# Unused bf16 matmuls in TensorE's waits between and inside the routing stages of a four-layer mixture-of-experts kernel

## The diff under test

A helper issues n matmuls of 128x128 constant weights (`ones`, bf16) with 512 columns of `bias_hi` (bf16) into the second y bank, whose content nobody reads before it is written anew. It is called in five places: 60 times ahead of layers 1, 2 and 3, once the last y of the layer before has been scaled; 10 times in layer 1 ahead of the wait for the mask; 25 times in layers 0 and 1 behind the position counts; and 12 times in layers 0 and 1 behind the index maps. In layer 0 the first call waits until `bias_hi` is made.

```diff
+            def keep_busy(n):
+
+                for _ in range(n):
+                    pe.matmul(y_ps[1][:, 0:512], ones[:, :], bias_hi[:, 0:512], start=True, stop=True)
+
...
                     pe.wait_ge(s_y, F)
+                    keep_busy(60)
                     pe.wait_ge(s_gst, PAIRS_PER_LAYER * (l + 1))
...
+                if l == 1:
+                    keep_busy(10)
                 pe.wait_ge(s_mask, l + 1)
...
                 mm.then_inc(s_pos, 1)
+                if l < 2:
+                    if l == 0:
+                        pe.wait_ge(s_split, 7)
+                    keep_busy(25)
                 if ly.shared:
...
                 mm.then_inc(s_hotu, 1)
+                if l < 2:
+                    keep_busy(12)
                 if ly.shared:
```

## The program it belongs to

```python
x = x + _L0_ffn_ref(_L0_cond_ref(x, fside, fside, L0_w, L0_u, cond), ...)  # 16 experts, top 4, hidden 256
x = x + _L1_ffn_ref(_L1_cond_ref(x, fside, fside, L1_w, L1_u, cond), ...)  # 8 experts, top 2, hidden 256
x = x + _L2_ffn_ref(_L2_cond_ref(x, fside, fside, L2_w, L2_u, cond), ...)  # 16 experts, top 2, hidden 176, 1 shared
x = x + _L3_ffn_ref(_L3_cond_ref(x, fside, fside, L3_w, L3_u, cond), ...)  # 8 experts, top 2, hidden 512, 1 shared

# cond: forward and backward scans of exp(k)*v and exp(k), then
base = sigmoid(r) * (num / maximum(den, 1e-08))
# ffn, with combine the normalised top-k weights of the router:
out = sum over experts e of combine[:, e] * (act(x @ w_gate[e]) * (x @ w_up[e])) @ w_down[e]
```

## Baseline

| what | value |
|---|---|
| median of 3 runs | 821.43 us (817.14 to 826.77) |
| profiled execution | 818.14 us, span 816.4 us |
| TensorE matmul busy | 593.6 us, 73% of the span |
| VectorE, ScalarE, GpSimd busy | 413.7, 320.1, 358.0 us |
| mean granted TensorE clock | 0.922 |

### Its profile

How to read it: one execution, slowest core, us unless ns; L and a number is a source line. 1 busy time by engine, 2 the same in 40 slices (tenths; PEclk the granted TensorE clock), 3 DMA queues, 4 the chain that set the end, 5 groups by cost and what they waited for, 6 DMA issues and landing times.

```text
span 816.4 us, 10317 instructions
## 1 busy us (share of the span) xinstructions
PE 593.6 (73%) x2440; PEld 371.1 (45%) x2452; DVE 413.7 (51%) x851; ACT 320.1 (39%) x758; POOL 358.0 (44%) x282
## 2 busy tenths in 40 slices
PE   0033169999999551787764968889739999999991
PEld 0032135566666351344444535555434656565660
DVE  6997846767677125566643726557126112121221
ACT  4322044655544240565542446665423222222210
POOL 3201047787777403276660325887702302444332
PEclk9999999999999855899995899989958999999996
DMA  7980334665655561587746155766595201232317
GB/s 242 435 247 0 107 107 104 123 126 105 124 105 114 88 202 42 102 221 193 194 54 207 46 157 123 177 152 173 77 340 189 73 26 28 40 53 40 46 21 179
DMA packets 68373, 105.78 MB, mean 130 GB/s; under 512 B 12496, under 2 KB 57136, under 8 KB 67680
## 3 DMA queue, kind: packets, MB, share of 16 engines
q1 hardware_dynamic: 44512, 71.78, 26.5%
q0 software_dynamic: 23808, 33.35, 24.3%
HBM read 73.42 MB, written 31.68 MB: 129 GB/s over the span
## 4 chain that ended last, share of the span: by engine, by line
PE 33%; DMA 8%; DVE 6%; issue 6%; POOL 5%; ACT 4%; SPq 1%; ACTq 0%; POOLq 0%; DVEq 0%
PE ps L669 13%; PE ps L692 6%; PE ps L567 5%; PE ps L584 3%; POOL acc_dram L492 3%; DMA acc_dram<-yb,idx_map 2%; DMA route<-acc_dram 2%; POOL xg L483 2%; DMA xg<-xin_dram,idx_map 2%; DMA route<-in_fsideT 2%; PE ps L650 2%; DVE route L925 2%; PE ps L680 1%; SPq L369 1%; ACT L858 1%
## 5 line engine op out<-in xcount | busy, mean ns | idle before, releaser
L492 POOL DMA_INDIRECT acc_dram<-yb,idx_map x124 | 203.5, 1641 | 214.1 <-ACT yb L886 184.6
L669 PE MATMUL ps<-arena,tT 128*128 x588 | 265.9, 582 | 0.8 <-issue 0.2
L483 POOL DMA_INDIRECT xg<-xin_dram,idx_map x124 | 129.6, 1045 | 74.4 <-DVE idx_map L1142 37.9
L692 PE MATMUL ps<-arena,aT 128*128 (+1 forms) x588 | 155.0, 388 | 0.0
L669 PEld LDWEIGHTS ps<-arena,tT 128*128 128x128 f32 x588 | 108.0, 196 | 79.4 <-issue 70.0
L692 PEld LDWEIGHTS ps<-arena,aT 128*128 128x128 f32 (+1 forms) x588 | 100.2, 191 | 19.7 <-issue 11.4
L925 DVE TENSOR_TENSOR act<-s,ps 128x176 f32<-128x176 f32 (+2 forms) x85 | 39.9, 469 | 127.1 <-ACT s L858 93.0
L858 ACT ACTIVATE s<-ps 128x256 f32<-128x256 f32 (+2 forms) x124 | 50.2, 405 | 134.7 <-PE ps L669 134.6
L886 ACT ACTIVATE yb<-ps,xg 128x256 f32<-128x256 f32 x124 | 58.8, 474 | 92.5 <-PE ps L692 86.9
L650 PE MATMUL ps<-ident,xg 128*128 128x128 f32 x248 | 51.3, 290 | 47.7 <-ACT tT L848 25.9
L650 PEld LDWEIGHTS ps<-ident,xg 128*128 128x128 f32 x248 | 30.9, 145 | 75.9 <-issue 56.6
(11 more groups left out here) (164 smaller groups left out, 693.4 us busy)
## 6 DMA issues: line engine op xcount, KB each, us to landing
arena<-in_w SPq DMA_DIRECT2D x18, 768.0 KB, 5.3
arena<-in_w SPq DMA_DIRECT2D x4, 3072.0 KB, 20.1
arena<-in_w SPq DMA_DIRECT2D x17, 480.0 KB, 5.5
arena<-in_w SPq DMA_DIRECT2D x1, 6144.0 KB, 20.3
xin_dram<-route SPq DMA_DIRECT2D x4, 1024.0 KB, 4.6
acc_dram<-x_sb SPq DMA_DIRECT2D x4, 1024.0 KB, 7.4
x_sb<-acc_dram SPq DMA_DIRECT2D x16, 256.0 KB, 4.6
route<-acc_dram SPq DMA_DIRECT2D x16, 256.0 KB, 5.3
```

The costliest lines, as they stand in the source:

```text
L483: pool.indirect_dma_start(out=xg[:, q, 0:ly.row], out_offset=None, in_=xin_dram[l], in_offset=bass.IndirectOffsetOnAxis(ap=idx_map[:, r:r ...
L492: pool.indirect_dma_start(out=acc_dram[l][q], out_offset=bass.IndirectOffsetOnAxis(ap=idx_map[:, r:r + 1].bitcast(U32), axis=0), in_=yb[:, ...
L669: mm = pe.matmul(to[:, 0:w], tT[:, g % 2, c, :], W[l][:, bass.ds(e, 1), w1_at(c) + o:w1_at(c) + o + w].rearrange("p o n -> p (o n)"), star ...
L692: mm = pe.matmul(y_ps[g % 2][:, 0:D], aT[0:w, g % 2, j, :], W[l][0:w, bass.ds(e, 1), w2_at(j):w2_at(j) + D].rearrange("p o n -> p (o n)"), ...
```

## Expected

TensorE was taken to bound the expert blocks but idle between layers and restart cold. Gains of 2.0, 1.2, 2.0, 1.2 and 1.5 us, about 8 us off 821.4, gave 813.5 us, range 804 to 821 us.

## On the chip

The edit saved 0.54% of the run time.

| | before | after |
|---|---|---|
| median | 821.38 us (20 runs, 814.37 to 830.18) | 817.78 us (20 runs, 811.14 to 823.54) |
| ratio | 1 | 0.9946, 95% interval 0.9922 to 0.9971 |
| profiled execution | 818.14 us, span 816.4 us | 812.90 us, span 811.1 us |
| TensorE matmul busy | 593.6 us (73%) | 655.8 us (81%) |
| mean granted TensorE clock | 0.922 | 0.951 |

The ratio compares fast runs alone and is worth 4.4 us (2.4 to 6.4 us), while the medians are 3.6 us apart. The two profiled executions are 5.2 us apart.

What follows compares the result with a forecast made beforehand.

Steps and rivals of the forecast that it cites:

- layer 1's router matmuls: Second layer's 32 router matmuls, 6.83 us before, would gain up to 3.0 us from a kept-up clock, 2.0 counted.
- the transposes: Transposes at three layer boundaries, held by VectorE's parts, would gain some 0.4 us each, 1.2 us together.
- the shared layers: Two shared layers, where light router matmuls can let the clock drop anyway, would gain 1.5 us together.
- That the fillers start warm and end too early: Ahead of layer 1, 60 warm fillers would last 13.2 us and end 4.4 us ahead of the transposes.
- Had the 60 started cold: Counter-case: 60 cold fillers last 26 us, delay transposes some 8 us at three boundaries, about 845 us; called unlikely.
- The doubt had been named: The 4.4 us wait exceeds the 3.3 us after which the clock fell, so part of the benefit would be lost.
- Layer 0's first block: Layer 0's first expert block would gain 1.7 us plus 0.3 us for its transposes, 2.0 us.
- Layer 1's first block: Layer 1's first expert block would gain about 1.2 us.

## Afterwards

### Why the prediction was right in direction and range, and wrong in where the gain comes from

The forecast was a gain of 8 us, to 813.5 us. The measured ratio is worth a gain of 4.4 us (2.4 to 6.4), and the median is 817.78 us. The direction and the range of 804 to 821 us held, and the size was nearly twice too large. Of the 8 us, 4.7 us were to come with the 60 fillers (the new matmuls) ahead of each of layers 1 to 3: 2.0 us for layer 1's router matmuls, 1.2 us for the transposes, 1.5 us in the shared layers. That is the step that failed. The other 3.2 us were to come from first expert blocks that start warm (at full clock, where cold is half) in layers 0 and 1, and would by themselves have given 818.2 us. That the time still fell into the range owes much to the range's width.

**The main cause.** What is gained goes with the short runs of fillers in the routing of layers 0 and 1. With these alone the kernel took 0.9970 of the time before (0.9942 to 0.9998), some 2.5 us less. The 60 fillers ahead of each layer bring nothing that could be measured by themselves: with them alone the ratio is 1.0024 (0.9987 to 1.0061), a gain of 1.1 us at most, and the three boundaries, from a layer's last y matmul to the next layer's first position matmul, took 91.65 us with the change and 92.00 us before. They end 3.7 to 5.2 us before the transposes can start. The clock is still full through that wait and falls as the transposes run (ahead of layer 2 it was 1.00 from 432.5 to 437.4 us and 0.53 from there to 441.0 us). With 74 in place of 60 the idle rest was 0.9 to 1.5 us, all transposes ran at full clock (2.37 us in place of 3.35 to 3.65), these boundaries took 83.8 us and the kernel 0.9909 of the time before (0.9878 to 0.9940). Some 3 us of that difference at the boundaries are one layer's router matmuls at 6.84 us, of which more below. With the same 264 fillers cut to 8 columns the ratio was 0.9991 (0.9955 to 1.0027), so it is the work and not the instructions that counts.

**That the fillers start warm and end too early: right.** 60 were put at 13.2 us and took 13.12 us; the remaining wait was put at 4.4 us and was 3.68, 5.15 and 4.50 us. The Trainium skill, in "TensorE: Matmul & The Clock Gate", section "Wait — 56ns, not 53.3ns?", has 512-column matmuls starting every 426.7 ns cold and 215.7 ns warm. The trace agrees, with 5.04 us for 12 cold fillers and 13.12 us for 60 warm ones. Had the 60 started cold, the time would have been some 845 us by the prediction's estimate; in no profile did they.

**Layer 1's router matmuls, 2.0 us of the sum: wrong.** They took 6.84 us, as before (6.83). What failed lies in the reading of the kernel before: one trace's 6.83 us was taken for a fixed loss of layer 1. (The 3.84 us that it was compared with are 32 matmuls of 16 columns, in layer 2; layer 3's, of 8 columns as in layer 1, took 3.97 us.) Where the transposes before run cold, wholly or in part, the 32 router matmuls take either 3.7 to 4.1 us or about 6.8 us, and which one changes from execution to execution and from layer to layer. With layer 0's routing fillers alone, so nothing new ahead of layer 1, they took 3.92 us in layer 1 and 6.84 us in layer 3. Over the nine boundaries of three profiles with 60 fillers the slow value came four times, over the twelve of four profiles without them, or with 8 columns each, also four times. Nothing here shows that the 60 remove it. With 74 no boundary of the one profile was slow: 4.64, 3.66 and 3.66 us.

**The transposes, 1.2 us at three boundaries: too large.** They gained 0.82 us in layer 1 and nothing in layers 2 and 3 (3.58 and 3.37 us, before 3.51 and 3.35). The doubt had been named, that the clock may fall just as work starts, but the sum still counted a full 0.4 us at each.

**Layer 0's first block, 2.0 us: right in the change, not sure in each execution.** The second block's up matmuls start 25.05 us behind the position matmul in place of 27.28 us, and the layer is 189.17 us long in place of 191.13 us. Of the five profiles with these fillers at full width, three show a layer of 189.2 to 189.4 us. With the routing fillers of layers 0 and 1 alone the first up matmuls took 3.35 us and the layer 191.42 us. With the 60 and layer 0's routing fillers the block started warm, but a later wait of 1.85 us for a gather took the lead back, and the layer took 191.40 us.

**Layer 1's first block, 1.2 us: not there in the change.** Its profile shows 3.37 us (before 3.01). With 74 fillers it was 1.97 us, with the routing fillers alone 1.92 us; in all five profiles without routing fillers of full width there it was 2.88 to 3.62 us. In the two warm cases the twelve fillers ahead of the block ran partly cold, so they lasted 4.44 and 4.10 us and reached to the first gathered rows. In the change they ran warm, lasted 2.75 us and left 1.40 us idle. The ten fillers ahead of the mask ran cold, 4.43 us where 3.17 us were to be filled, and delayed the position matmuls by 0.9 us. This cost nothing: the first up matmuls start 19.80 us behind the last router matmul, before 19.93 us.

**The shared layers, 1.5 us: not shown.** The first shared up matmuls of layer 3 took 5.38 us in place of 6.73 us with the change. But they took 5.35 us with the routing fillers of layers 0 and 1 alone, so with no filler ahead of layer 3, and 6.27 us with the 60 alone. In layer 2 they took 4.18 us in place of 4.11 us.

**What stays open.** The routing fillers alone show 2.5 us of the 4.4 us, and the intervals are too wide to say whether the 60 add to them. Layer 0's routing fillers alone gave 0.9986 (0.9950 to 1.0023), and with the 60 besides 1.0006 (0.9972 to 1.0040). So layer 1's routing fillers have a part, but by which path isn't shown, as its first block was cold in the change's profile. From the last router matmul to the last y, layer 1 took 115.7 to 118.2 us in the three profiles with these fillers and 116.8 to 120.3 us in the five without. The intervals are some 3 us wide to each side. Layer 2's blocks, which no edit touched, took between 132.98 and 137.37 us from profile to profile, and 140.14 us with 74 fillers. In that last profile the clock fell to 0.50 in the shared expert's matmuls, and of the 7.9 us gained at the boundaries over the change only 2.8 us reached the end.

### What to carry to other kernels

Fillers that keep the clock up must reach to the moment at which real work can start. Here those that ended 3.7 to 5.2 us before it bought nothing that could be measured, while those that left 0.9 to 1.5 us shortened the three boundaries from 91.7 to 83.8 us. Count them from the idle time that the trace shows in front of the work, and then read the idle time that is left. A gain at one stage has to be followed to the end: in the profile with 74 fillers layer 2 lost most of it again, as its shared matmuls ran cold. A value at half clock in one trace can be chance: look at the same work in other layers and other executions before you put its difference into a sum.

### What the runs showed of the hardware that was not expected

- A layer's 32 router matmuls behind cold transposes took either 3.7 to 4.1 us or 6.8 us. Both values came in one execution for matmuls of the same size (before: 6.83 us in layer 1, 3.97 us in layer 3).
- Matmuls of 8 columns did not always hold the clock. With 74 fillers it was at 1.00 ahead of layer 1's router matmuls (295.41 to 300.05 us), 0.80 on average from 295 to 300 us and 0.52 from 300 to 305 us, while in layer 3 it stayed at 1.00 through all of them.
- Cold fillers just ahead of the work could serve as well as warm ones. In layer 0 twelve of them ran cold for 5.04 us, and the clock was back at full for the first block (1.88 us). It went with the idle time that was left ahead of the block: with 0.88 to 1.73 us in four profiles its first up matmuls took 1.88 us, with 2.09 us in a fifth 3.35 us. In layer 1 warm ones that left 1.40 us and then 0.64 us idle, with two light transposes between, did not serve: 3.37 us.
- The Trainium skill, in "TensorE: Matmul & The Clock Gate", section "HAM oscillation — how this bites in real kernels", describes matmul bursts that each start at the lower clock because a DMA wait comes between them. The trace agrees, with a wait that ends with VectorE's parts of x: in the kernel before, all three boundaries begin with transposes of 3.35 to 3.65 us, and with the short waits left by 74 fillers they take 2.37 us.
